# Reordering the steps of a six-layer local-attention transformer: the gelu, the V projections, the norms and the inner loop

## The edit

- The middle sequences of a layer are written out instead of looped.
- V is projected in the steps p = 0, 3, 4, 7 instead of 0, 3, 6, 7; the residual sum is written back in p = 6 instead of 5.
- VectorE does the reciprocal (`sums`) behind the rotation instead of at the head of the step, and kr and rq (`unit`) ahead of the masking (`masked`).
- In p = 3 of odd sequences the gelu takes the place of the exponentials, and its table is loaded ahead of the copy of the transposes. The exponentials left out are done in p = 4, ahead of its own; in that step VectorE does `unit` after `masked` and `sums` at the end, and GpSimd weights (`scaled`) after qkr.
- The gates of p = 1, 2 come ahead of the exponentials.
- One of the four weightings is a tensor_tensor with a broadcast operand.

```diff
-VSTEP = (0, 3, 6, 7)
+VSTEP = (0, 3, 4, 7)
...
             def middle(l):
-                sequence(l, 3, 1)
-                with eng.Fori(2, B // 2 - 1) as h:
-                    for par in range(2):
-                        sequence(l, 2 * h + par, par)
-                sequence(l, B - 2, 0)
+                for s in range(3, B - 1):
+                    sequence(l, s, s % 2)
... TensorE
-                        pe.wait_ge(v_ready, 4 * n + 2 + FIRST)
+                        pe.wait_ge(v_ready, 4 * n + 3 + FIRST)
...
-                    vb = FF if p == 3 else YY
+                    vb = FF if p in (3, 4) else YY
...
-                    if p == 6 and k1:
+                    if p == 7 and k1:
                         pe.wait_ge(xm_ready, n + FIRST)
... and kr_ready awaited beside rq_ready
... VectorE: reciprocal taken from the head of the step, kr and rq from behind the masking
+                late = odd and k2 and p == 4
+                if not late:
+                    sums(G, p, k0, k1)
+                    unit(G, p, k0, k1)
+                masked(G, p, k0, k1)
+                if late:
+                    unit(G, p, k0, k1)
...
-                if k1 and p == 5:
+                if k1 and p == 6:
                     dve.wait_ge(xs2_ready, n + FIRST)
                     x = slot(stream, at[1])
                     v.tensor_tensor(x, YY[:, 0:T], x, ALU.add).then_inc(xm_ready, 1)
...
+                if late:
+                    sums(G, p, k0, k1)
... ScalarE
+                turn = odd and k2 and p == 3
+                if turn:
+                    nc.scalar.preload_act_table_set("gelu_and_others")
                 if present(p, 4, k0, k1):
                     act.wait_ge(t_done, G - 3 + FIRST)
...
+                if k2 and p in (1, 2):
+                    gate(n - 2, p, odd, k3)
+                if turn:
+                    act.wait_ge(fgate_ready, (n - 1) * FC + FIRST)
+                    a(fgate[:, :, :, :], fgate[:, :, :, :], ACT.Gelu).then_inc(fact_ready, 2)
+                    nc.scalar.preload_act_table_set("natural_log_exp_and_others")
+                else:
+                    if odd and k2 and p == 4:
+                        exponentials(G - 1, 3, k0, k1)
+                    exponentials(G, p, k0, k1)
...
-                if k2 and p < 3:
-                    gate(n - 2, p, odd, k3)
+                if k2 and p == 0:
+                    gate(n - 2, 0, odd, k3)
...
-                if odd and k2 and p == 3:
-                    nc.scalar.preload_act_table_set("gelu_and_others")
-                    act.wait_ge(fgate_ready, (n - 1) * FC + FIRST)
-                    a(fgate[:, :, :, :], fgate[:, :, :, :], ACT.Gelu).then_inc(fact_ready, 2)
-                    nc.scalar.preload_act_table_set("natural_log_exp_and_others")
... GpSimd
-                if present(p, 3, k0, k1):
-                    pool.wait_ge(rec_ready, G - 2 + FIRST)
                 if k0:
                     pool.wait_ge(qkx_ready, G + 1 + FIRST)
                     g.tensor_tensor(qks[:, p % 2, :], qkx[:, p % 2, :], sinw[:, :], ALU.mult).then_inc(qks_ready, 1)
...
+                late = odd and k2 and p == 4
+                if not late:
+                    scaled(G, p, k0, k1)
                 if k0:
...
                     g.tensor_tensor(qkr[:, par, :], qkc[:, par, :], qks[:, par, :], ALU.add).then_inc(qkr_ready, 1)
+                if late:
+                    scaled(G, p, k0, k1)
```

More of the change, by code:

```diff
@@ L668, in step @@
                     pe.wait_ge(w1_in, l * 16 + 16)
+                    pe.wait_ge(kr_ready, G + FIRST)
                     pe.wait_ge(rq_ready, G + FIRST)
@@ L859, in step @@
                     v.stream_shuffle(qkx[:, p % 2, :], qk[:, :], SWAP).then_inc(qkx_ready, 1)
+                late = odd and k2 and p == 4
[5 more added lines that the diff above has]
+                    unit(G, p, k0, k1)
+                if role == "second" and p == 7:
+                    dve.wait_ge(b1_done, l + 1 + FIRST)
+                    v.tensor_tensor(b1g[:, :], NV[:, B1_AT:B1_AT + 2 * FC], wf[:, F_B1:F_B1 + 2 * FC], ALU.add)\
+                        .then_inc(b1_ready, 1)
@@ new lines, in step @@
+                if k1 and p == 7:
+                    dve.wait_ge(frstd_ready, n + FIRST)
+                    v.tensor_tensor(xn[:, :], FF[:, 0:T], rstd[:, :], ALU.mult).then_inc(fxn_ready, 1)
+                if k1 and p == 6:
+                    dve.wait_ge(xs2_ready, n + FIRST)
+                    x = slot(stream, at[1])
+                    v.tensor_tensor(x, YY[:, 0:T], x, ALU.add).then_inc(xm_ready, 1)
+                if k0 and p in VSTEP:
+                    g = VSTEP.index(p)
+                    h, t = g // TQ, g % TQ
+                    dve.wait_ge(v_done, 4 * n + g + 1 + FIRST)
+                    if k1:
+                        dve.wait_ge(pv_done, (n - 1) * NCH + 4 * (h + 1) + FIRST)
+                    v.tensor_copy(vs[:, t, 4 * h:4 * (h + 1), :, :].rearrange("p c i e -> p (c i e)"), (FF if p in (3, 4) else YY)[:, :])\
+                        .then_inc(v_ready, 1)
@@ new lines, in step @@
+                if role == "second" and p == 5:
+                    dve.wait_ge(w1_in, l * 16 + 16)
+                    dve.wait_ge(w1r_ready, l + FIRST)
+                    v.tensor_scalar(w1g[:, :], wf[:, F_1:F_G], wf[:, F_G:F_G + 1], None, ALU.mult)\
+                        .then_inc(w1g_ready, 1)
+                if present(p, 4, k0, k1):
+                    c = (p - 4) % NCH
+                    dve.wait_ge(pv_done, G - 3 + FIRST)
+                    if c == 0 and k1:
+                        dve.wait_ge(y_done, n - 1 + FIRST)
+                    v.tensor_copy(aot[:, odd if p >= 4 else 1 - odd, c, :], OO[:, 0:T]).then_inc(aot_ready, 1)
@@ new lines, in step, with sums, unit @@
+                if late:
+                    sums(G, p, k0, k1)
+            def sums(G, p, k0, k1):
+                if present(p, 3, k0, k1):
+                    dve.wait_ge(p_ready, G - 2 + FIRST)
+                    if present(p, 5, k0, k1):
+                        dve.wait_ge(sc_ready, G - 4 + FIRST)
+                    v.reciprocal(rec[:, (p - 3) % 2, :], psum[:, (p - 3) % 2, :]).then_inc(rec_ready, 1)
+            def unit(G, p, k0, k1):
+                if present(p, 1, k0, k1):
+                    par = (p - 1) % 2
+                    dve.wait_ge(rn_ready, G + FIRST)
+                    dve.wait_ge(qkr_ready, G + FIRST)
+                    if present(p, 3, k0, k1):
+                        dve.wait_ge(s_done, G - 2 + FIRST)
+                        dve.wait_ge(max_ready, G - 2 + FIRST)
+                    v.scalar_tensor_tensor(kr[:, par, :], NV[:, 0:T], NORM_MAX, qkr[:, par, T:2 * T],
+                                           ALU.min, ALU.mult).then_inc(kr_ready, 1)
+                    v.tensor_scalar(rq[:, par, :], NV[:, T:T + 4], NORM_MAX, -1.0, ALU.min, ALU.mult).then_inc(rq_ready, 1)
@@ L860, in step, with masked @@
+            def masked(G, p, k0, k1):
                 if present(p, 2, k0, k1):
@@ L874, in step @@
                     last.then_inc(max_ready, 1)
[L875 to L891, removed]
-                if k1 and p == 5:
-                    dve.wait_ge(xs2_ready, n + FIRST)
-                    x = slot(stream, at[1])
-                    v.tensor_tensor(x, YY[:, 0:T], x, ALU.add).then_inc(xm_ready, 1)
@@ L896, in step @@
[L896 to L915, removed]
             def value(m, j, par, k3):
@@ L1094, in step, with exponentials @@
                     act.wait_ge(b1_ready, l + 1 + FIRST)
-                if odd and k2 and p == 3:
-                    nc.scalar.preload_act_table_set("gelu_and_others")
-                    act.wait_ge(fgate_ready, (n - 1) * FC + FIRST)
-                    a(fgate[:, :, :, :], fgate[:, :, :, :], ACT.Gelu).then_inc(fact_ready, 2)
-                    nc.scalar.preload_act_table_set("natural_log_exp_and_others")
+            def exponentials(G, p, k0, k1):
+                if present(p, 2, k0, k1):
+                    par = p % 2
+                    act.wait_ge(max_ready, G - 1 + FIRST)
+                    if present(p, 4, k0, k1):
+                        act.wait_ge(rec_ready, G - 3 + FIRST)
+                    for i in range(HPC):
+                        for t, (lo, hi) in enumerate(((0, P), (P, SPAN))):
+                            k = HPC * t + i
+                            last = a(pp[:, par, i, lo:hi], pp[:, par, i, lo:hi], ACT.Exp, bias=nb[:, par, k:k + 1],
+                                     scale=-1.0, accum_out=psum[:, par, k:k + 1])
+                    last.then_inc(p_ready, 1)
             def gate(m, j, par, k3):
@@ L1145, in shift, with scaled @@
                 pool.wait_ge(xr_ready, 2 * m + 2 + FIRST)
+            def scaled(G, p, k0, k1):
+                if present(p, 3, k0, k1):
+                    par = (p - 3) % 2
+                    pool.wait_ge(rec_ready, G - 2 + FIRST)
```

(8 more changed lines are left out.)

## What the kernel has to compute

```python
def attn_layer(x, Wqkv, qs, ksc, Wo):          # 16 heads of 64
    q, k, v = jnp.split(x @ Wqkv, 3, -1)
    ...
    q = l2norm(q) * qs
    k = l2norm(k) * ksc
    q = q * cos * scale + rotate_half(q) * sin * scale
    k = k * cos * inv + rotate_half(k) * sin * inv
    out = local_attention(q, k, v)              # softmax over windows of 32 and the one before
    return out @ Wo
def ffn_layer(x, g, bln, W1, b1, W2, b2):
    xn = (x - mu) / jnp.sqrt(var + 1e-05) * g + bln
    a, gate = jnp.split(xn @ W1 + b1, 2, -1)
    return a * jax.nn.gelu(gate, approximate=False) @ W2 + b2
for i in range(DEPTH):                          # 6
    x = attn_layer(shift_tokens(x), ...) + x
    x = ffn_layer(shift_tokens(x), ...) + x
```

## Baseline

| what | before |
|---|---|
| time, median of 3 (lowest, highest) | 4972.85 us (4953.17, 4980.8) |
| profiled execution: its time, its span | 4966.66 us, 4964.8 us |
| busy: TensorE, VectorE, ScalarE, GpSimd | 92%, 76%, 70%, 74% |
| granted TensorE clock, mean | 0.961 |
| chain that ended last: PE, DVE, issue, ACT, POOL | 32%, 25%, 15%, 13%, 12% |
| VectorE's reciprocal waiting for ScalarE's exponentials, 700 to 4900 us | 376.0 us, 676 times |
| a table load, the gelu of two sequences, a table load | 1.28, 1.48, 1.28 us |

### Its profile

How to read it: one execution, slowest core, us unless ns; L and a number is a source line. 1 busy time by engine, 2 the same in 40 slices (tenths; PEclk the granted TensorE clock), 3 DMA queues, 4 the chain that set the end, 5 groups by cost and what they waited for, 6 DMA issues and landing times.

```text
span 4964.8 us, 122156 instructions
## 1 busy us (share of the span) xinstructions
PE 4579.2 (92%) x33712; PEld 3591.1 (72%) x33712; DVE 3755.5 (76%) x14136; ACT 3462.2 (70%) x11475; POOL 3698.2 (74%) x5602
## 2 busy tenths in 40 slices
PE   8999799999899999999999999999999999999997
PEld 5666577777777777777777777777777777777775
DVE  5666587778778777777787777777777777877876
ACT  4555477777767777777777767777777777777775
POOL 4444588778878778777788877778877878877875
PEclk9999799999999999999999999999999999999999
DMA  1000000000000000000000000000000000000000
GB/s 68 0 0 0 14 2 1 1 1 1 9 17 1 1 1 1 9 17 1 1 1 1 9 16 1 1 1 1 23 2 1 1 1 2 11 2 1 1 1 18
DMA packets 8849, 29.97 MB, mean 6 GB/s; under 512 B 704, under 2 KB 5568, under 8 KB 7232
## 3 DMA queue, kind: packets, MB, share of 16 engines
q1 hardware_dynamic: 8256, 23.92, 1.3%
HBM read 21.82 MB, written 2.10 MB: 5 GB/s over the span
## 4 chain that ended last, share of the span: by engine, by line
PE 32%; DVE 25%; issue 15%; ACT 13%; POOL 12%; DVEq 2%; ACTq 0%; POOLq 0%; DMA 0%; SPq 0%
ACT pp L1064 8%; DVE pp L871 7%; DVE qkx L859 6%; DVE qkc L858 6%; POOL pp L1167 4%; PE TN L679 4%; POOL qks L1161 4%; PE QY L561 2%; POOL qkr L1177 2%; PE TN L681 2%; PE OO L525 2%; PE TN L508 2%; PE TN L587 2%; PE QY L563 2%; PE QY L562 2%
## 5 line engine op out<-in xcount | busy, mean ns | idle before, releaser
L1161 POOL TENSOR_TENSOR qks<-qkx,sinw 128x512 f32<-128x512 f32 x768 | 980.0, 1276 | 885.9 <-DVE qkx L859 869.7
L1064 ACT ACTIVATE pp<-pp,nb 128x128 f32<-128x128 f32 (+1 forms) x3072 | 1235.9, 404 | 312.6 <-DVE nb L871 312.6
L1167 POOL TENSOR_SCALAR pp<-pp,rec 128x128 f32<-128x128 f32 (+1 forms) x3072 | 1127.0, 386 | 4.1 <-DVE rec L827 4.1
L871 DVE CUSTOM_DVE_ANT_0 pp<-SS,cst,rq 128x128 f32<-128x128 f32 (+1 forms) x3072 | 946.2, 364 | 127.3 <-PE TN L587 56.9
L1050 ACT ACTIVATE pt<-TN 128x512 f32<-128x512 f32 x768 | 458.7, 597 | 753.6 <-PE TN L587 753.2
L1177 POOL TENSOR_TENSOR qkr<-qkc,qks 128x512 f32<-128x512 f32 x768 | 983.8, 1281 | 0.2
L679 PE MATMUL TN<-sq,cst 128*128 128x256 f32 x1536 | 526.3, 425 | 132.7 <-DVE rq L884 125.7
L858 DVE TENSOR_TENSOR qkc<-QY,cosw 128x512 f32<-128x512 f32 x768 | 527.8, 687 | 146.1 <-PE QY L563 137.3
L1064 ACT ACTIVATION_READ_ACCUMULATOR pp<-pp,nb 128x1 f32 x3072 | 574.6, 187 | 0.0
L859 DVE STREAM_SHUFFLE qkx<-QY 128x512 f32<-128x512 f32 x768 | 563.4, 734 | 0.0
L646 PE MATMUL OO<-pt,vs 128*64 128x160 f32 x3072 | 390.0, 333 | 170.3 <-ACT pt L1050 165.4
(11 more groups left out here) (153 smaller groups left out, 10865.2 us busy)
## 6 DMA issues: line engine op xcount, KB each, us to landing
wa<-in_attn_w SPq DMA_DIRECT2D x6, 1538.0 KB, 6.8
wf<-in_ffn_w SPq DMA_DIRECT2D x6, 512.0 KB, 3.5
wf<-in_ffn_w SPq DMA_DIRECT2D x6, 388.0 KB, 4.1
stream<-in_x SPq DMA_DIRECT2D x4, 512.0 KB, 12.1
out_y<-skip SPq DMA_DIRECT2D x4, 512.0 KB, 3.6
toep<-in_toeplitz SPq DMA_DIRECT2D x1, 1536.0 KB, 10.5
cst<-in_consts SPq DMA_DIRECT2D x1, 1296.5 KB, 7.2
wf<-in_ffn_w SPq DMA_DIRECT2D x6, 192.5 KB, 2.4
```

Source lines behind the costliest of these rows:

```text
L871: last = v.tensor_tensor_reduce(pp[:, par, i, lo:hi], SS[:, i, lo:hi], cst[:, C_LOCAL + lo:C_LOCAL + hi], rq[:, par, k:k + 1], BIG, ALU.ad ...
L1064: last = a(pp[:, par, i, lo:hi], pp[:, par, i, lo:hi], ACT.Exp, bias=nb[:, par, k:k + 1], scale=-1.0, accum_out=psum[:, par, k:k + 1])
L1161: g.tensor_tensor(qks[:, p % 2, :], qkx[:, p % 2, :], sinw[:, :], ALU.mult).then_inc(qks_ready, 1)
L1167: last = g.tensor_scalar(pp[:, par, i, lo:hi], pp[:, par, i, lo:hi], rec[:, par, k:k + 1], 1.0, ALU.mult, ALU.mult)
```

## On the chip

The kernel now needs 4.7% less time.

The changed kernel takes 4733.55 us (median of 4, 4731.31 to 4734.7), the kernel before 4968.84 us in the same comparison: a ratio of 0.9534, 95% interval 0.9512 to 0.9556, or 235 us less. The forecast was 4730 us.

What follows compares the result with a forecast made beforehand. The prediction saw TensorE held up by gelu stalls with lower clock, waits for rq and loop jumps. Its sum was 4973 - 136 - 75 - 35 = 4727 us, given as 4730, between 4640 and 4840.

Steps and rivals of the forecast that it cites:

- a rest of about 1.2 us: Loss left per gelu after the change: late weighting delays VectorE's transposition and the next rotation, too short to drop the clock.
- the exponentials put off to the next step: Exponentials of p = 3 done in p = 4, making room for the gelu; part of the forecast 136 us saving.
- A V projection more in step 4 to give TensorE work: In p = 4, one more V projection gives TensorE work around the gelu; no separate size given.
- TensorE's wait for rq: Ordinary steps: 115 us of waiting in all should mostly go with VectorE's new order; 75 us counted.
- Steps 2 and 3, full of matmuls: Steps full of matmuls: TensorE is busy anyway, so the 115 us rq wait was counted as only 75 us saved.
- The jumps of the inner loop: Loop jumps cost VectorE 41.6 us at 28 places; written out they go, perhaps 35 us of the end.
- the rq term: The 75 us saving counted for TensorE's waits for VectorE's rq in ordinary steps.
- the two terms of the gelu: Cost of 4.04 us per gelu before the change and a rest of about 1.2 us after, at 48 gelus.

## Review

### Why the prediction was right

**The main cause: the gelu no longer stalls TensorE, which also kept its clock.** The forecast was that a gelu, with its two table loads in one block on ScalarE, costs 4.04 us in stall and lower clock, that a rest of about 1.2 us stays, and that 2.8 us at each of 48 gelus are saved, 136 us. With the gelu and its two table loads put back as one block at the end of the step, and all else as in the changed kernel, the kernel took 4870.67 us against 4733.55: 137 us, 2.86 us each. The rest is 43.07 - 41.59 = 1.48 us, the mean of an odd sequence (3 to 13) less that of an even one (4 to 14). The forecast took the cost from the kernel before, where it is 46.97 - 43.04 = 3.93 us by the same measure; with all else changed the block costs 46.34 - 41.58 = 4.76 us. So 3.28 us are saved in these sequences and less in those at the ends of a layer, and cost and rest were both put too low: that their difference came out is partly luck. With the block back, steps 4 and 5 (counted as p, from 0) of odd sequences took 8.03 and 7.61 us, against 5.27 and 6.21; steps 6 and 7 took 0.9 us less. Step 4 is the stall, 2.11 us in the gelu looked at; step 5 is the clock, which in the stretch behind it was 0.54 with TensorE busy all through. Over the whole span the mean granted clock was 0.961 before, 0.984 with the change and 0.959 with the block back. The traces part the two: over steps 4 and 5 of these odd sequences TensorE idles 2.16 us in the mean with the block back and 0.51 us with the change, and is busy 13.48 and 10.97 us with the same matmuls. So 1.65 us per gelu are stall and 2.51 us are matmuls that ran slower; the clock is the larger part.

**What inside this part did it: the place of the loads and the gelu, not the postponed exponentials.** The forecast gave the gain to three things together: the first load in a wait, the gelu in the place of the exponentials, and the exponentials put off to the next step. The last was a wrong step. With the exponentials left in their step behind the gelu, the kernel took 4720.92 us, no slower. What counts is how long ScalarE's next copy of the transposes is held back after the squares of step 3 (each takes 0.59 us: they start at 3912.11, 3879.97 and 3886.20 in the three traces): with the block at the end it starts 3919.89 - 3912.70 = 7.2 us after the squares end, with the early gelu and the exponentials behind it 3885.58 - 3880.56 = 5.0, with the exponentials postponed 3890.46 - 3886.79 = 3.7. The first stalls TensorE for 2.11 us, the second for 0.46. Of the 2.2 us between the first two, 1.28 are the first load, now ahead of the copy in step 3, and 0.63 a wait of the exponentials for the masking, in which the gelu now runs; the two moves were not tried apart. What the postponed exponentials save in step 4 they lose in steps 5 and 6. That is the rest as the forecast had it: VectorE's transposition waits 1.61 us for the late weighting, and the rotation behind it starts only at 3896.12, 1.7 us after its matmuls ended. It also stayed too short to lower the clock, as forecast: in steps 4 to 7 of the odd sequences 3 to 13 no time at the lower level is on record, though in step 5 of sequence 15 there are 1.14 us of it in the mean. With the exponentials left in their step 42.68 - 41.60 = 1.08 us of the rest stay, 0.50 of them in step 4.

**A V projection more in step 4 to give TensorE work: wrong.** The forecast counted it as a help against the stall. With the V projections and the residual sum put back alone the kernel took 4716.63 us, no slower. Without the projection step 4 of even sequences gets 0.69 us shorter (4.58) and step 6 0.37 us longer (4.84), and odd sequences take 43.07 us either way, so the work moves and saves nothing.

**TensorE's wait for rq: right, a little less than forecast.** TensorE's product of the norms waited for rq, the four columns of inverse norms that VectorE made behind the masking. The saving was put at 75 us, from kr and rq ahead of the masking and the reciprocal behind the rotation. With kr and rq alone put back, the kernel took 4795.87 us: 62 us more. With the reciprocal put back as well it took 4793.2: there the reciprocal's place is worth nothing. The reciprocal alone was not put back. The two traces show the ring of engines that wait for each other, in step 7 of an even sequence. Before (start us, us, engine, line, operation, idle before):

```profile
2043.51 0.36 PE L561 MATMUL QY<-xh,wr 128*128 128x256 f32 x1
...
2045.12 0.73 DVE L859 STREAM_SHUFFLE qkx<-QY 128x512 f32<-128x512 f32 x1
...
2046.02 0.35 DVE L871 CUSTOM_DVE_ANT_0 pp<-SS,cst,rq 128x128 f32<-128x128 f32 x1 [0.18 <-issue]
...
2046.28 0.59 ACT L1055 ACTIVATE sq<-QY 128x512 f32<-128x512 f32 x1
...
2047.51 0.15 DVE L884 TENSOR_SCALAR rq<-TN 128x4 f32<-128x4 f32 x1
...
2047.81 0.67 PE L679 MATMUL TN<-sq,cst 128*128 128x256 f32 x2 [0.67 <-DVE rq L884]
...
2048.68 0.36 PE L561 MATMUL QY<-xh,wr 128*128 128x256 f32 x1
```

The same timeline of the changed kernel:

```profile
3862.13 0.36 PE L558 MATMUL QY<-xh,wr 128*128 128x256 f32 x1
...
3863.75 0.74 DVE L852 STREAM_SHUFFLE qkx<-QY 128x512 f32<-128x512 f32 x1
...
3864.77 0.15 DVE L914 TENSOR_SCALAR rq<-TN 128x4 f32<-128x4 f32 x1
3864.84 0.34 DVE L929 CUSTOM_DVE_ANT_0 pp<-SS,cst,rq 128x128 f32<-128x128 f32 x1
3864.96 0.59 ACT L1075 ACTIVATE sq<-QY 128x512 f32<-128x512 f32 x1
...
3865.75 0.70 PE L678 MATMUL TN<-sq,cst 128*128 128x256 f32 x2
...
3866.65 0.37 PE L558 MATMUL QY<-xh,wr 128*128 128x256 f32 x1
```

Before, the squares (sq) were ready at 2046.28 + 0.59 = 2046.87, but the product of the norms had to wait for rq, which came behind the four maskings, and the next Q and K matmuls stand behind that product in TensorE's order: projection, rotation, masking, rq, norms, projection, in 2048.68 - 2043.51 = 5.17 us, though TensorE idled 0.67 us of them. In the changed kernel rq ends at 3864.92 and the squares at 3865.55, so rq is the earlier of the two, and TensorE goes through without a wait, in 4.52 us. Steps 2 and 3, full of matmuls, did not change, as forecast (5.28 and 5.27 us). Steps 0 and 1 got longer, which the forecast did not have: in even sequences they take 5.45 and 5.56 us with kr and rq first and 5.24 and 5.28 with these two alone put back, so that 0.49 of the 1.38 us gained in steps 6 and 7 are lost again. Why is not shown.

**The jumps of the inner loop: right.** The forecast was 35 us; with the inner loop alone put back the kernel took 4766.86 us, 33 us more.

**The sum.** Forecast 136 + 75 + 35 = 246 us, measured 235; the three parts undone one by one cost 137 + 62 + 33 = 232. That the forecast came within 4 us of the time is partly luck: the rq term was 13 us too large, the time it started from, 4973 us, 4 us above the one measured beside the changed kernel, and the two terms of the gelu were off by amounts that cancel. The gates ahead of the exponentials and the broadcast product in the weighting were not tried alone. In the trace the broadcast product took 401 ns in the mean, and the same product took 374 ns in its old form, so it saved nothing by itself.

### What to carry to other kernels

A long block on an engine that is busy only 70% of the time can still set the pace, if something TensorE needs each step stands behind it in that engine's order: put the table load into a wait that is there anyway, and the long instruction ahead of work that nobody needs soon. Price a stall of TensorE with the step that follows at half clock, not only with its own idle time: here it was 1.65 us of stall and 2.51 us of slower matmuls. In a ring of engines, look for the small result (here four columns of norms) that stands behind a long one in its producer's order, and put it first. A wait that is large in the list can be worth nothing: VectorE's 419.2 us for the exponentials went when the reciprocal moved, but a wait of 302.7 us for GpSimd came in its place, and the time did not change. TensorE's wait of 125.9 us for rq was worth 62. And where a reordering has done its work, look at who is in the chain now: here GpSimd, with 24%.

### What the runs showed of the hardware

A stall of TensorE of 2.11 us at granted clock 1.00 was followed by a stretch of 7.50 us at 0.54, about its lower level of 1.2 GHz, in which it was busy throughout; a stall of 0.46 us in the same place left it at 1.00, its upper level of 2.4 GHz.

A switch of ScalarE's table cost 1.28 us and nothing beside it: the gelu, started at 3886.68, ends 1.49 us later at 3888.17, the load starts at 3888.18 and ends 1.28 us later at 3889.46, and the logarithm starts at 3889.48. All 95 loads between two activations in this trace took 1.28 us, with 0.02 us or less of idle time on either side. The Trainium skill's page "ScalarE: Activation LUTs", section "What ACT_TABLE_LOAD costs", gives about 1283 ns for the load and about 1380 ns more for a drain at every switch. This trace agrees with the first number and shows no gap for the second, and the measurement decides.

A turn of the loop over two sequences, with all engines jumping, cost about 1.1 us of the whole time: 33 us over 30 turns.
